# Loads on one queue interleaved with duplications, routing and table steps re-divided, and a new order of the first products

## The chip, the cores and the metric

One core of a Trainium2 chip runs the whole program. The metric is the device time of one execution in microseconds (us); smaller is better. The kernel uses TensorE (PE in the profile), VectorE (DVE), ScalarE (ACT), GpSimd (POOL), and the queue of SyncE (SP), which issues most DMAs.

## What is computed

One pre-norm transformer layer on 8 sequences of 512 tokens with 256 features: causal attention with 16 heads of 64, then a mixture of 8 experts with the two best per token.

```python
x = x + attention(layernorm(x), W_K, W_Q, W_V, W_O)      # 8 x 512 x 256
xt = layernorm(x).reshape(-1, 256)
gates = softmax(xt @ gate_w)
topk_g, topk_i = top_k(gates, 2)
tok_w = topk_g.sum(-1)                                    # weight of a token
sel = one_hot(topk_i).any(1)                              # its two experts
h = gelu(xt @ w1[e] + b1[e])                              # 256 -> 128
y = h @ w2[e] + b2[e]                                     # 128 -> 256
out = x + sum_e y[e] * sel[:, e] * tok_w
```

## The kernel before

Everything is float32. Matmul operands are split in a rounded part and a remainder ("hi" and "lo"): ScalarE copies a PSUM bank rounded, VectorE subtracts (k_hi and k_lo, q_hi and q_lo, z_part), and TensorE sums three products for one.

**Attention** runs over 8 batches of 16 heads; two heads are a pair and share a K and a Q product. For each head TensorE computes four score tiles (line 1342), VectorE adds the mask and takes minima (line 917), ScalarE exponentiates with row sums (line 658), VectorE takes reciprocals (line 929, two groups of two tiles), GpSimd divides (line 529; VectorE in the first two heads, which GpSimd spends on weight remainders, line 538), TensorE transposes, ScalarE copies the result, and TensorE multiplies with V. K of a pair lies in partitions 0 to 63 for one head and 64 to 127 for the other, and each half is copied to the other by two DMAs, `duplicate(pair)` (line 357), which SyncE issues when k_lo(pair) is done. The scores of a pair's first head wait for them and for q_lo(pair). Products of the next pairs, value tiles, output products, transposes of normalised tokens and router logits (the "units", line 63) are set between the heads by an order written out by hand; every engine follows its own program in that order and waits on semaphores.

**Start.** SyncE loads the first tokens and the weights. TensorE computes K and Q of pair 0, K of pair 1, then filler matmuls (keep_busy), the scores of head 0, the four value tiles of batch 0, Q of pair 1, the scores of head 1. SyncE's queue after duplicate(1) holds the token loads of batches 2 to 7 (line 378), the zero rows (385) and seven column writes (389) before duplicate(2).

**Routing.** Batches 0 to 5 are routed while the attention of two batches later runs: at its head 0 VectorE computes gates and comparisons, at head 1 eight small steps of `select`, each waiting for the one before, ahead of the reciprocals of head 1 (lines 1167 to 1169), at head 2 the places of the tokens; GpSimd then scatters tokens to their expert's region in DRAM. In the last batch `block_tables` (line 1072) works out in 23 small steps on VectorE, at heads 6 to 10, which blocks of 256 rows belong to which expert. At head 11 VectorE normalises batch 6 (line 882, its scaling is line 889). Expert weights are loaded and split in heads 10 to 15; GpSimd's remainders of the first weights are line 562, and SyncE loads the second weights into their place when each is done (line 418). ScalarE fills two masks for the transposed selection at head 12 (line 703).

**Grouped experts.** 31 blocks of 256 rows: load, transpose, up, gelu, down, weight, scatter. **Dense experts**: batches 6 and 7 go through all eight experts with a mask; `result` (line 1266) weights and adds the four token tiles, two in one PSUM bank and two in another, while the grouped results of batches 0 to 5 are collected. Two DMAs store the last batch.

## Time and profile before

| | us |
|---|---|
| median of 3 runs | 1050.35 (1048.74 to 1052.08) |
| the profiled execution | 1050.17 |
| its span, first to last instruction | 1048.4 |
| TensorE busy | 1015.0 |
| ScalarE busy | 776.3 |
| VectorE busy | 708.4 |
| GpSimd busy | 417.1 |

All engines work beside one another, so busy times don't add up. The mean granted clock of TensorE was 0.997, where 1.00 is 2.4 GHz. The chain that ended last is TensorE for 82% of the span, VectorE 8%, ScalarE 4%, GpSimd 2%, DMA 1%. In a view, a bracket at the end of a row gives the idle time of the engine before it and what released it. L1299 is a helper's line that stands for every split product.

### The profile page before, as it was taken

Reading aid. Unit: us, or ns where it says so; the run is one execution under the profiler, and the core shown is the slowest. Engines: PE = TensorE matmul, PEld = TensorE weight load, DVE = VectorE, ACT = ScalarE, POOL = GpSimd, SP = SyncE. Lnnn points to the kernel's source line nnn. Section 1 sums busy time; section 2 is a strip of 40 time slices with the busy share of each in tenths; the row PEclk is TensorE's granted clock in tenths of the full one; section 3 lists DMA queues with packets and bytes.
Section 4 is the critical chain, followed back from the end, with each engine's and each line's share of the span. In section 5 each row is a group of like instructions: output and inputs, shape, how many; then the busy total and the mean of one; then the engine's idle time right before and its main releaser. Section 6 shows DMA issues by size and latency. Waiting matters only on the chain.

```text
span 1048.4 us, 19715 instructions
## 1 busy us (share of the span) xinstructions
PE 1015.0 (97%) x6352; PEld 804.8 (77%) x6352; DVE 708.4 (68%) x2213; ACT 776.3 (74%) x1991; POOL 417.1 (40%) x688
## 2 busy tenths in 40 slices
PE   7899999999999999999999999999999999899998
PEld 4677777777877777778777777778777767699987
DVE  5666556677676667667676766776766678577657
ACT  5778877878787768686878778786877688846653
POOL 3332323332643254323533263326432544557730
PEclk9999999999999999999999999999999999999999
DMA  6811111111211122111211121112111432568556
GB/s 221 232 41 42 41 41 41 41 40 27 67 51 41 41 61 62 31 36 43 75 41 42 41 81 42 41 28 64 50 42 41 112 92 73 141 162 209 158 214 237
DMA packets 58581, 83.55 MB, mean 80 GB/s; under 512 B 19056, under 2 KB 45232, under 8 KB 57712
## 3 DMA queue, kind: packets, MB, share of 16 engines
q1 hardware_dynamic: 53200, 67.82, 24.6%
q0 software_dynamic: 5280, 14.47, 3.8%
q8 instruction: 52, 0.85, 0.3%
q14 instruction: 49, 0.40, 0.1%
HBM read 26.06 MB, written 22.62 MB: 46 GB/s over the span
## 4 chain that ended last, share of the span: by engine, by line
PE 82%; DVE 8%; ACT 4%; POOL 2%; issue 2%; DMA 1%; SPq 0%; DVEq 0%; ACTq 0%
PE aux_bank L1299 16%; PE kq_bank L1299 16%; PE sc_bank L1352 12%; PE z_bank L1384 12%; PE pt_bank L1366 11%; DVE s_sb L924 3%; PE pt_bank L1506 2%; ACT pt_sb L674 2%; PE sc_bank L1579 2%; DVE q_stk L913 2%; POOL s_sb L535 1%; PE kq_bank L1493 1%; PE sc_bank L1493 1%; PE sc_bank L1484 1%; PE aux_bank L1395 1%
## 5 line engine op out<-in xcount | busy, mean ns | idle before, releaser
L535 POOL TENSOR_SCALAR s_sb<-s_sb,row_inv 128x512 f32<-128x512 f32 x504 | 262.5, 539 | 510.7 <-DVE row_inv L933 509.1
L662 ACT ACTIVATE s_sb<-s_sb,neg_max 128x512 f32<-128x512 f32 (+3 forms) x512 | 282.0, 554 | 13.2 <-DVE neg_max L924 7.1
L924 DVE CUSTOM_DVE_ANT_0 s_sb<-sc_bank,mask 128x512 f32<-128x512 f32 (+3 forms) x512 | 220.4, 486 | 86.1 <-PE sc_bank L1352 85.6
L674 ACT ACTIVATE pt_sb<-pt_bank 128x512 f32<-128x512 f32 (+1 forms) x384 | 198.7, 518 | 59.0 <-PE pt_bank L1366 57.7
L1299 PE MATMUL kq_bank<-xnT,w_split 128*128 128x512 f32 x762 | 205.6, 405 | 2.8 <-DVE k_dup L903 1.8
L1366 PE MATMUL pt_bank<-ident,s_sb 128*128 128x128 f32 x1280 | 188.6, 278 | 16.8 <-ACT pt_sb L674 10.6
L1352 PEld LDWEIGHTS sc_bank<-k_dup,q_stk 128*128 128x128 f32 x1024 | 172.8, 190 | 27.7 <-issue 5.6
L1352 PE MATMUL sc_bank<-k_dup,q_stk 128*128 128x512 f32 (+3 forms) x1024 | 179.1, 318 | 3.2 <-issue 2.7
L1299 PEld LDWEIGHTS kq_bank<-xnT,w_split 128*128 128x128 f32 x762 | 134.1, 188 | 50.5 <-issue 13.8
L1366 PEld LDWEIGHTS pt_bank<-ident,s_sb 128*128 128x128 f32 x1280 | 140.0, 141 | 37.6 <-issue 22.9
L1384 PE MATMUL z_bank<-pt_sb,v_sb 128*64 128x512 f32 (+3 forms) x1024 | 166.4, 446 | 1.0 <-ACT pt_sb L674 0.7
L655 ACT ACTIVATE q_stk<-kq_bank 64x512 fp32r<-64x512 f32 x126 | 74.7, 593 | 72.7 <-PE kq_bank L1299 71.9
L933 DVE RECIPROCAL row_inv<-row_sum 128x2 f32<-128x2 f32 x256 | 41.8, 165 | 109.6 <-ACT s_sb L662 105.7
L1384 PEld LDWEIGHTS z_bank<-pt_sb,v_sb 128*64 128x64 f32 x1024 | 62.0, 136 | 55.4 <-issue 44.5
L1299 PE MATMUL aux_bank<-w_split,xnT 128*128 128x512 f32 x372 | 102.3, 410 | 0.3 <-ACT v_sb L638 0.3
L1299 PEld LDWEIGHTS aux_bank<-w_split,zT 128*128 128x128 f32 x744 | 90.0, 188 | 12.2 <-issue 12.2
L662 ACT ACTIVATION_READ_ACCUMULATOR s_sb<-s_sb,neg_max 128x1 f32 x512 | 97.9, 191 | 0.0
L1299 PE MATMUL aux_bank<-w_split,zT 128*128 128x256 f32 x744 | 95.9, 285 | 0.0
L903 DVE TENSOR_TENSOR k_dup<-kq_bank,k_dup 64x512 fp32r<-64x512 f32 x128 | 87.8, 686 | 1.5 <-ACT k_dup L648 0.6
L913 DVE TENSOR_TENSOR q_stk<-kq_bank,q_stk 64x512 fp32r<-64x512 f32 x126 | 86.8, 689 | 2.9
L648 ACT ACTIVATE k_dup<-kq_bank 64x512 fp32r<-64x512 f32 x128 | 75.9, 593 | 13.0 <-PE kq_bank L1299 11.6
L1299 PEld LDWEIGHTS aux_bank<-w_split,xnT 128*128 128x128 f32 x372 | 65.1, 188 | 22.5 <-issue 5.8
(212 smaller groups left out, 1066.8 us busy)
## 6 DMA issues: line engine op xcount, KB each, us to landing
k_dup<-k_dup SPq DMA_DIRECT2D x128, 256.0 KB
xnT<-grouped_x SPq DMA_DIRECT2D x31, 256.0 KB
x_sb<-x SPq DMA_DIRECT2D x8, 512.0 KB, 7.4
y<-x_sb SPq DMA_DIRECT2D x7, 512.0 KB, 4.1
v_sb<-token_y SPq DMA_DIRECT2D x3, 1024.0 KB, 7.0
grouped_x<-mask SPq DMA_DIRECT2D x8, 257.0 KB, 2.6
v_sb<-w SPq DMA_DIRECT2D x8, 256.0 KB, 3.6
w_split<-token_y SPq DMA_DIRECT2D x2, 1024.0 KB, 11.9
```

The lines of the kernel that those rows point to most:

```text
L535: last = pool.tensor_scalar(s, s, row_inv[:, head % 2, t:t + 1], 1.0, ALU.mult, ALU.mult)
L648: last = act.activation(k_dup[r, pair % 2, head, 0, :], kq_bank[r, :], ACT.Copy)
L655: last = act.activation(q_stk[r, pair % 2, head, :], q_bank[pair][r, :], ACT.Copy)
L662: act.activation(s, s, ACT.Exp, bias=neg_max[:, head % 2, t:t + 1], scale=-1.0, accum_out=row_sum[:, head % 2, t:t + 1]).then_inc(exp_done, 1)
L674: act.activation(pt_sb[:, pair % 2, head % 2, at:at + width], pt_bank[n % 2][:, 0:width], ACT.Copy)\
L903: last = dve.tensor_tensor(k_dup[r, pair % 2, head, 1, :], kq_bank[r, :], k_dup[r, pair % 2, head, 0, :].bitcast(F32), ALU.subtract)
L913: last = dve.tensor_tensor(q_stk[o, pair % 2, head, :], q_bank[pair][r, :], q_stk[r, pair % 2, head, :].bitcast(F32), ALU.subtract)
L924: dve.tensor_tensor_reduce(out=s_sb[:, head % 2, S_AT[t]:S_AT[t] + n], in0=sc_bank[unit][:, at:at + n], in1=mask[:, SEQ - n:SEQ], scale=-S ...
L1299: last = pe.matmul(out_ap, s, v, start=(n == 0), stop=(n == len(terms) - 1))
L1352: last = pe.matmul(sc_bank[unit][:, at:at + n], q_stk[:, pair % 2, head % 2, t * P:(t + 1) * P], k_dup[:, pair % 2, head % 2, part, 0:n], ...
L1366: last = pe.transpose(pt_bank[n % 2][:, at:at + P], s_sb[:, head % 2, col:col + P], ident[:, :])
L1384: last = pe.matmul(z_bank[64 * head:64 * head + 64, j * P:SEQ], v_sb[:, j, f:f + DH], pt_sb[:, pair % 2, head, PT_AT[j]:PT_AT[j] + n], sta ...
```

## The change

It has six parts.

- *First products.* Q of pair 1 goes to a bank of its own and is computed, with value tile 0, before the scores of head 0, in place of three filler matmuls. ScalarE and VectorE split K and Q of pair 1 ahead of the exponentials and the mask of head 0. ScalarE copies value tile 0 there too.
- *SyncE's queue.* The token load of batch b (2 to 7) comes right behind duplicate(b). The zero rows, one DMA before, become seven, each with its column write, behind duplicate(8) to duplicate(14).
- *Routing.* `select` at head 1 is divided: two steps before the reciprocals, six behind.
- *Tables.* The 23 steps go to heads 6 to 11 as 6, 2, 2, 3, 4 and 6, instead of 5, 5, 5, 5 and 3 at heads 6 to 10. At head 11 they stand before normalise_moe. SyncE waits for the whole table before it loads blocks.
- *Selection masks.* ScalarE fills them in blocks 2 and 4 of the grouped stage instead of at head 12.
- *Last result.* A semaphore (y_half) says that tiles 0 and 1 are complete; VectorE starts on them then and waits for all only before tiles 2 and 3.

```diff
--- before.py
+++ after.py
@@ -252,7 +252,7 @@
         z_bank = bank("z_bank")
...
 
-        q_bank = [pt_bank[0] if pair == 0 else kq_bank for pair in range(NPAIR * NB)]
+        q_bank = [pt_bank[pair] if pair < 2 else kq_bank for pair in range(NPAIR * NB)]
         up_bank = [kq_bank, pt_bank[0], pt_bank[1], z_bank]
...
         selT_bank = aux_bank
@@ -302,20 +302,20 @@
         got_sum, got_used = sem("got_sum"), sem("got_used")
...
         h_hi_ready, h_lo_ready = sem("h_hi_ready"), sem("h_lo_ready")
-        y_ready, res_ready = sem("y_ready"), sem("res_ready")
+        y_ready, y_half, res_ready = sem("y_ready"), sem("y_half"), sem("res_ready")
         selT_made, selT_ready = sem("selT_made"), sem("selT_ready")
...
         STATS_BESIDE, RSQRT_IN, NORM_IN, MXT_IN, LOGITS_BESIDE = (5, 6, 7), 5, (13, 14, 15, 16), (19, 21), 24
-        SELT_IN = 6
+        SELT_IN, SELT_ZERO_IN = 6, (2, 4)
         GATES_AT, SELECT_AT, SELT_AT = 0, 1, 3
...
 
-        TABLES_IN = (6, 7, 8, 9, 10)
+        TABLES_IN = {6: (0, 1), 7: (2,), 8: (3,), 9: (4,), 10: (5,), 11: (6, 7)}
 
...
         W1_LO_IN, W2_LO_IN = {11: (0, 1), 12: (2, 3)}, {13: (0, 1), 14: (2, 3)}
@@ -375,19 +375,23 @@
                   .then_inc(d_small, 16)
...
             duplicate(1)
-            for b in range(2, NB):
+
+            def load_tokens(b):
                 sp.dma_start(x_tiles(b, 0, NT).rearrange("p (t d) -> p t d", t=NT),
...
 
-            sp.wait_ge(pad_set, 1)
-            sp.wait_ge(const_set, 9)
             zeros = mask[:, 0:D + 1]
-            sp.dma_start(xs[NE * REGION:NROWS, 0:D + 1].rearrange("(s p) d -> p s d", p=P),
-                         zeros.unsqueeze(1).broadcast_to([P, SPARE_ROWS // P, D + 1])).then_inc(d_pad, 16)
-            for i in range(NE - 1):
+
+            def no_expert(i):
+
                 at = NE * REGION + i * GB
+                sp.wait_ge(pad_set, 1)
+                sp.wait_ge(const_set, 9)
+                sp.dma_start(xs[at:at + GB, 0:D + 1].rearrange("(s p) d -> p s d", p=P),
+                             zeros.unsqueeze(1).broadcast_to([P, 2, D + 1])).then_inc(d_pad, 16)
                 sp.dma_start(xs[at:at + GB, D + 1:D + 2].rearrange("(s p) d -> p s d", p=P),
                              free_route[:, 2 * i:2 * i + 2].unsqueeze(2), allow_slow_non_contiguous=True).then_inc(d_pad, 16)
+
             def pad(experts):
...
                 sp.wait_ge(tab_step, 1)
@@ -402,6 +406,10 @@
 
...
                 duplicate(pair)
+                if pair < NB:
+                    load_tokens(pair)
+                elif pair < NB + NE - 1:
+                    no_expert(pair - NB)
             pad(range(0, NE // 2))
...
             pad(range(NE // 2, NE))
@@ -442,7 +450,8 @@
                                      w1[a + 4 * i].rearrange("(c p) h -> p c h", p=P)).then_inc(d_w1_raw, 16)
...
             sp.wait_ge(d_scatter, 16 * 2 * NT * NS)
-            sp.wait_ge(d_pad, 16 * (3 * NE))
+            sp.wait_ge(d_pad, 16 * (2 * (NE - 1) + 2 * NE))
+            sp.wait_ge(tab_step, TAB_ALL)
             sp.wait_ge(kq_ready, 2 * NPAIR * NB)
...
                 load_block(j)
@@ -700,10 +709,6 @@
                     weight_hi(w2_raw[:, 2 * half:2 * half + 2, :], w_half(1, half), d_w2, 16 * NT, moe_w_hi)
...
                     weight_hi(b2_raw, b2s[0], d_b2, 16 * NT, moe_w_hi)
-                if b == NB - 1 and h == 12:
-                    for buf in range(2):
-                        act.activation(selT[buf].rearrange("p (a n) -> p a n", a=2),
-                                       mask[:, 0:SEQ // 2].unsqueeze(1).broadcast_to([P, 2, SEQ // 2]), ACT.Copy)
 
...
             for u in range(NC):
@@ -724,8 +729,11 @@
                             take_unit(unit)
...
                         z_part(pair - 2)
-                    if pair + 1 < NPAIR * NB:
+                    if pair + 1 < NPAIR * NB and head != 1:
                         (k_hi if h % 2 == 0 else q_hi)(pair + 1)
+                    if head == 0:
+                        q_hi(1)
+                        take_unit(("v0", 0, 0), start_bank[0])
                     for unit in behind_q:
...
                     if h % 2 == 1:
@@ -745,7 +753,7 @@
                     if h == 15 and b > 0:
...
                     if head == 0:
-                        for t in range(NT):
+                        for t in range(1, NT):
                             take_unit(("v0", 0, t), start_bank[t % 2])
...
                     prepare_experts(b, h)
@@ -811,6 +819,9 @@
                     block_weights(j + 2)
...
                     hidden(j + 1)
+                if j in SELT_ZERO_IN:
+                    act.activation(selT[SELT_ZERO_IN.index(j)].rearrange("p (a n) -> p a n", a=2),
+                                   mask[:, 0:SEQ // 2].unsqueeze(1).broadcast_to([P, 2, SEQ // 2]), ACT.Copy)
                 if j == SELT_IN + 1:
...
                 if j in NORM_IN:
@@ -1071,7 +1082,7 @@
 
...
 
-                done = [(1, 6, 11, 16, TAB)[part]]
+                done = [(1, 4, 7, 9, 11, 14, 18, TAB)[part]]
 
...
                     done[0] += 1
@@ -1098,28 +1109,31 @@
                     link(dve.tensor_scalar(limit, counts[:, 0:most], float(GB), None, ALU.mult))
...
                                            limit.unsqueeze(1).broadcast_to([P, NE, most]), ALU.is_gt))
+                if part == 1:
                     link(dve.tensor_reduce(blocks, over, AX.X, ALU.add))
                     link(dve.tensor_tensor(ahead, before[:, :, :], blocks.unsqueeze(1).broadcast_to([P, NE, NE]), ALU.mult))
-                if part == 1:
                     link(dve.tensor_reduce(first, ahead, AX.X, ALU.add))
+                if part == 2:
                     link(dve.tensor_tensor(end, first, blocks, ALU.add))
...
                                            block_no.unsqueeze(2).broadcast_to([P, NBLK, NE]), ALU.is_le))
+                if part == 3:
                     link(dve.tensor_reduce(owner, past, AX.X, ALU.add))
                     link(dve.tensor_tensor(past, past, blocks.unsqueeze(1).broadcast_to([P, NBLK, NE]), ALU.mult))
-                if part == 2:
+                if part == 4:
                     link(dve.tensor_reduce(passed, past, AX.X, ALU.add))
...
                     link(dve.tensor_scalar(passed, passed, float(GB), None, ALU.mult))
+                if part == 5:
                     link(dve.scalar_tensor_tensor(passed, owner, float(REGION), passed, ALU.mult, ALU.add))
                     link(dve.tensor_copy(tab_row, passed))
-                if part == 3:
                     link(dve.tensor_scalar(owner, owner, float(NE - 1), None, ALU.min))
                     link(dve.tensor_copy(tab_exp, owner))
+                if part == 6:
                     link(dve.tensor_scalar(hot[:, 0:1], channel, float(NE), None, ALU.subtract))
...
                     link(dve.scalar_tensor_tensor(block_hot, owner, hot[:, 0:1], past[:, :, 0], ALU.is_equal, ALU.add))
-                if part == 4:
+                if part == 7:
                     link(dve.tensor_scalar(past[:, :, 1], owner, 3.5, -15.0, ALU.is_gt, ALU.mult))
...
                     link(dve.tensor_copy(tab_slot, passed))
@@ -1151,11 +1165,14 @@
                             xnt_lo(unit)
...
                         z_part(pair - 2)
+                    if head == 0:
+                        k_lo(1)
+                        q_lo(1)
                     mask_and_max(head)
...
                             xnt_lo(unit)
-                    if pair + 1 < NPAIR * NB:
+                    if pair + 1 < NPAIR * NB and head > 1:
                         (k_lo if h % 2 == 0 else q_lo)(pair + 1)
...
                         take_logits(b - 1)
@@ -1165,8 +1182,10 @@
                         if b - 2 == NS - 1:
...
                     if h == 1 and 0 <= b - 2 < NS:
-                        select(b - 2)
+                        select(b - 2, 0)
                     invert(head, not divides_on_pool(b, h))
+                    if h == 1 and 0 <= b - 2 < NS:
+                        select(b - 2, 1)
                     if h == LOGITS_IN and b > 0:
...
                     if h == 3 and b < NB - 1:
@@ -1190,7 +1209,8 @@
                     if b == 0 and h == 8:
...
                     if b == NB - 1 and h in TABLES_IN:
-                        block_tables(TABLES_IN.index(h))
+                        for part in TABLES_IN[h]:
+                            block_tables(part)
                     if b == NB - 1 and h == 11:
...
 
@@ -1265,7 +1285,10 @@
 
...
 
-                dve.wait_ge(y_ready, NE * (m + 1))
+                if tiles[0] == 0:
+                    dve.wait_ge(y_half, m + 1)
+                else:
+                    dve.wait_ge(y_ready, NE * (m + 1))
                 for t in tiles:
...
                         x_tiles(NS + m, t, 1), y_bank[m][t // 2][:, (t % 2) * D:(t % 2) * D + D],
@@ -1288,7 +1311,8 @@
                     result(0, FIRST_RESULT_AT[n])
...
                     combine(*piece)
-            result(ND - 1, range(NT))
+            result(ND - 1, (0, 1))
+            result(ND - 1, (2, 3))
 
...
         def _(pe):
@@ -1305,7 +1329,7 @@
                 bank = q_bank[pair] if unit == 1 else kq_bank
...
                     pe.wait_ge(kq_lo, 1)
-                elif pair > 0:
+                elif pair > 1:
                     pe.wait_ge(kq_lo, 2 * pair + unit)
...
                               [([w[r][:, c, cols * P:(cols + 1) * P] for r in range(2)],
@@ -1424,15 +1448,18 @@
             pe.wait_ge(w_lo, 2)
...
             k_or_q(1, wk, 0)
-            keep_busy(3)
+            k_or_q(1, wq, 1)
+            pe.wait_ge(vo_lo, 1)
+            v_product(("v0", 0, 0), start_bank[0])
             for b in range(NB):
...
                     if head == 0:
-                        pe.wait_ge(vo_lo, 1)
-                        for t in range(NT):
+
+                        pe.wait_ge(kq_lo, 4)
+                        for t in range(1, NT):
                             need(pe, aux_free, t + 1 if t > 1 else 0)
...
                     if head > 0:
@@ -1469,7 +1496,7 @@
                         if unit[0] == "v0" and not runs_first(unit, h):
...
                             v_product(unit)
-                    if h % 2 == 0 and pair + 1 < NPAIR * NB:
+                    if h % 2 == 0 and 0 < head and pair + 1 < NPAIR * NB:
                         k_or_q(pair + 1, wq, 1)
...
                         k_or_q(pair + 2, wk, 0)
@@ -1578,6 +1605,8 @@
                     for i, j in ((0, 0), (0, 1), (1, 0)):
...
                                          stop=(e == NE - 1 and t % 2 == 1 and i == 1))
+                    if e == NE - 1 and t == 1:
+                        last.then_inc(y_half, 1)
                 last.then_inc(y_ready, 1)
```

## Rows read from the trace of the kernel before

**Rows 1.** The page, part 1: busy us (share of the span) and instructions of TensorE.
```profile
PE 1015.0 (97%) x6352; PEld 804.8 (77%) x6352; DVE 708.4 (68%) x2213; ACT 776.3 (74%) x1991; POOL 417.1 (40%) x688
```

**Rows 2.** Chain that ended last, 0 to 80 us: start us, us, what.
```profile
18.48 4.00 DMA k_dup<-k_dup
...
41.02 0.70 DVE k_dup L903
...
48.91 2.69 issue
51.60 2.58 PE sc_bank L1352 x8
54.17 1.36 PE pt_bank L1366 x8
...
59.74 1.21 PE sc_bank L1352 x8
60.96 0.90 PE pt_bank L1366 x8
```

**Rows 3.** Stretch: us, busy PE, PEld, DVE, ACT, POOL, then PEclk, DMA share, GB/s.
```profile
51.50:55.00 3.50, 3.40 (x13) 3.25 (x14) 1.97 (x9) 0.00 (x0) 0.00 (x0) 0.52 0.00 0
```

**Rows 4.** Timeline of SyncE's queue, 20 to 60 us: start us, us, what is issued.
```profile
27.73 6.60 SPq L379 DMA_DIRECT2D x_sb<-x  x6
...
35.79 10.16 SPq L389 DMA_DIRECT2D grouped_x<-route  x7
```

**Rows 5.** Waits of SyncE's queue: us in total, times, longest.
```profile
SPq L362 <- DVE k_dup L903: 576.5, 63, 14.2
```

**Rows 6.** The page, part 6, DMA issues: KB each, median us to landing.
```profile
x_sb<-x SPq DMA_DIRECT2D x8, 512.0 KB, 7.4
```

**Rows 7.** Timeline of all engines, 26 to 38 us: start us, us, instruction.
```profile
28.71 1.52 PE L1299 MATMUL z_bank<-w_split,xnT 128*128 128x512 f32 x6
...
32.57 1.18 ACT L655 ACTIVATE q_stk<-kq_bank 64x512 fp32r<-64x512 f32 x2
...
32.75 4.62 POOL L540 TENSOR_TENSOR w_split<-pt_sb,w_split 128x2048 fp32r<-128x2048 f32 x1 [12.46 <-ACT w_split L622]
...
36.04 1.61 DVE L940 TENSOR_SCALAR s_sb<-s_sb,row_inv 128x512 f32<-128x512 f32 x1
```

**Rows 8.** Timeline, batch 2, head 1 and the start of head 2.
```profile
254.49 0.19 ACT L662 ACTIVATION_READ_ACCUMULATOR s_sb<-s_sb,neg_max 128x1 f32 x1
...
256.15 0.23 DVE L933 RECIPROCAL row_inv<-row_sum 128x2 f32<-128x2 f32 x2
...
258.52 1.09 PE L1366 MATMUL pt_bank<-ident,s_sb 128*128 128x128 f32 x8 [0.62 <-POOL s_sb L535]
```

**Rows 9.** Timeline, last batch, heads 7 and 8, VectorE and TensorE.
```profile
854.97 0.20 DVE L1104 TENSOR_REDUCE xn<-xn 128x8 f32<-128x64 f32 x1
...
856.20 0.41 DVE L1108 TENSOR_REDUCE xn<-xn 128x31 f32<-128x248 f32 x1
856.64 0.42 DVE L1109 TENSOR_TENSOR xn<-xn 128x248 f32<-128x248 f32 x1
...
860.78 1.66 PE L1299 MATMUL kq_bank<-xnT,w_split 128*128 128x512 f32 x6 [1.31 <-DVE k_dup L903]
```

**Rows 10.** Timeline, last batch, head 11: the last tile of VectorE's scaling, and GpSimd.
```profile
882.88 1.37 DVE L889 TENSOR_SCALAR xn<-x_sb,mv_moe,rstd_moe 128x256 f32<-128x256 f32 x1
...
882.78 2.63 POOL L562 TENSOR_TENSOR w_split<-v_sb,w_split 128x512 fp32r<-128x512 f32 x2
```

**Rows 11.** Chain that ended last, 852 to 926 us.
```profile
881.48 2.77 DVE xn L889 x4
...
890.88 2.50 POOL w_split L562 x2
```

**Rows 12.** Timeline, 1042 us to the end.
```profile
1044.13 0.87 DVE L1270 SCALAR_TENSOR_TENSOR x_sb<-sc_bank,tok_w,x_sb 128x256 f32<-128x256 f32 x2 [1.78 <-PE aux_bank L1579]
1044.92 0.86 DVE L1270 SCALAR_TENSOR_TENSOR x_sb<-aux_bank,tok_w,x_sb 128x256 f32<-128x256 f32 x2
```

## Prediction

> **What bounds the kernel now.** The page comes first: TensorE is busy 97% of the span [rows 1], so time can go only where TensorE stands, runs at the lower clock, or waits at either end. The chain that ended last is read next, for pieces that are not TensorE's. Three places stand out. In the first pairs the chain leaves TensorE for 2.69 us before the scores of head 4, and the next scores take 2.58 us where those of head 5 take 1.21 [rows 2]; over 51.5 to 55 us the granted clock is 0.52, mostly the 1.2 GHz level, against 1.00 before that standstill [rows 3]. In the second head of six batches, transposes wait 0.62 us for GpSimd's division [rows 8]. From head 10 of the last batch to the first grouped block the chain alternates between VectorE, ScalarE, GpSimd and DMA [rows 10, 11]: there a delay of VectorE reaches the end even though TensorE has slack. Between these places TensorE runs almost without a gap, so a saving ahead of such a stretch is kept.
>
> **The standstill at 48.9 us.** SyncE's queue holds six token loads (6.60 us of issue), the zero rows and seven small route columns (10.16 us for those seven) between duplications 1 and 2 [rows 4]. Duplication 2 is issued at 46 us though its K was split at 41.7 [rows 2], and the scores of head 4 stand for it. The change lets duplication 2 go first. With a transfer of 4.00 us as duplication 0 had [rows 2] plus 0.6 us of issue it lands about 46.3 on the old clock, ahead of 48.9. The 2.69 us go. The slow clock goes with its cause: (2.58 - 1.21) + (1.36 - 0.90) = 1.83 us [rows 2]. What is late next is the K of pair 3, whose split waits for head 4's masks on VectorE; adding up VectorE's work I estimate 0.2 us. Gain: 4.3 us (bounds 2.7, if the clock falls anyway, and 4.5). Each load now costs its issue (6.60/6 = 1.1 us [rows 4]) just behind a duplication, and each pair of pad writes some 2.5 us; the next duplication waits for VectorE anyway, 576.5 us over 63 times, 9.2 us each [rows 5], and a load lands in 7.4 us [rows 6]. Cover: that wait. Price taken: nothing. Tokens of batch 2 are first read by its statistics in batch 1, a hundred microseconds later.
>
> **The start.** Q of pair 1 and value tile 0 are computed where three filler matmuls and a wait for duplication 0 stood; the first scores still start when that lands, at 22.5 us [rows 2]. VectorE splits K and Q of pair 1 before the first mask, which starts 0.1 us later. Behind the first scores there is one product fewer in the value sequence, and no Q product before head 1. The value tiles alternate between two banks, each waiting for ScalarE's copy, so the last tile ends one step earlier: about 1.4 us from the 1.52 us product [rows 7], less the 0.1, is 1.25 us for the rounding of the output weights. ScalarE also drops 1.18 us of Q rounding from this spot [rows 7], which would make 2.4 us. But GpSimd's 4.62 us subtraction of those weights runs from 32.75 to 37.37, and VectorE's scaling of head 1, begun at 36.04, took 1.61 us for a 128x512 tile and ended 0.28 us after the subtraction [rows 7]: it waited for GpSimd, not for ScalarE. That subtraction starts only 1.25 us earlier, so the 1.18 us are absorbed. Gain 1.25 us; bounds 1.25 and 2.4.
>
> The Trainium skill (SBUF — State Buffer, Who interferes with whom) says that VectorE in a two-port mode and GpSimd hold the shared port pair exclusively, the later one blocking until the other instruction ends. By that rule this gain is 1.25 us and without it 2.4; the trace agrees with the rule (the 1.61 us row).
>
> **Routing around the reciprocals.** At head 1 of batches 2 to 7 the eight selection steps run before head 1's reciprocals. The last row sum was ready at 254.68, the reciprocals came at 256.15, and the transposes waited 0.62 us [rows 8]. With two steps ahead and six behind, reciprocals start at about 254.7, GpSimd ends about 257.0 to 257.4 even if the later steps slow it, and the transposes can start at 257.9. Queued behind the six moved steps on VectorE: a z split and the next mask; both wait for ScalarE or have slack of some 0.5 us. The rank matmuls need the steps at 258.8, and they end by 257.3. Six times 0.62 is 3.7 us (bounds 0, if another wait follows, and 3.9).
>
> **Tables of the last batch.** Five steps at head 7 push the mask and K split of head 8, and TensorE waits 1.31 us [rows 9]. The change leaves two of the five there; the three that go take 0.20 + 0.41 + 0.42 plus three gaps of 0.03, or 1.1 us [rows 9]. Head 6 gets one more of 0.20 us, which fits in VectorE's idle time there. Gain 1.1 us (bounds 0.9, 1.3). Heads 8 to 10 keep two to four steps, where TensorE does not wait longer than 0.2.
>
> Head 11 gets six steps and had none. They stand before the layer-norm scaling of batch 6's tokens (881.48, 2.77 us), which is in the chain [rows 11], and VectorE has no gap behind it up to head 12's first reciprocal. Queued behind it: the output add, a z split, head 12's masks, the K split of pair 63, a reciprocal, and through it GpSimd's division, its subtraction at 890.88 and the second weights' loads [rows 11]. At 0.20 to 0.42 us a step [rows 9] six cost 1.2 to 2.5. They also fall on GpSimd's work: tile 4 of that scaling took 1.37 us and ended just after GpSimd's first subtraction, of a pair lasting 882.78 to 885.41 [rows 10]. Steps caught there wait likewise, and the four tiles then follow 885.4 quickly, ending near 886.9 instead of 884.25. I take 2.6 us lost, nearest to that row; bounds 1.2 and 2.9.
>
> **ScalarE's zeroing, and the end.** The two masks copied for the transposed selection leave head 12, where the DMA for the second weights decides a little later, and go to blocks 2 and 4, where TensorE is fully busy and ScalarE is not: nothing (bounds a loss of 0.6 and a gain of 0.3). The added wait for the tables on SyncE is over by then. At the end the two halves of the last result ran 1044.13 and 1044.92 [rows 12]; the first now starts as TensorE finishes its bank, 0.7 us earlier, the second right behind it. Gain 0.65 us (bounds 0.4, 0.8).
>
> **Sum.** 4.3 + 1.25 + 3.7 + 1.1 - 2.6 + 0 + 0.65 = 8.4 us. The profiled execution took 1050.17 us (span 1048.4 and 1.8 around it), 0.18 below the median of the runs; 1050.17 - 8.4 = 1041.8 us.
>
> **Rivals.**
> *Head 11's steps are cheap or off the chain.* For it: they are tiny, and TensorE is not what the chain waits for there. Against: the chain goes through exactly this VectorE row. It gives the 2.6 back: 1039.2 us. Chance 0.12.
> *No waiting between VectorE and GpSimd.* The start gains 2.4 and head 11 loses 2.3: 8.4 + 1.15 + 0.3 = 9.9, 1040.3 us. Against: the 1.61 and 1.37 us rows. Chance 0.13.
> *The clock falls in the last batch.* The K split's delay makes TensorE stand some 2 us near 889, where it did not; a fall there costs what it cost at the start, 1.83 us: 1043.6 us. Against: the chain there is not TensorE's. Chance 0.10.
> *A wait takes the place of one removed.* The duplication of pair 2 stays late, or the routing transposes wait for ScalarE's copies: about 4 us less gain, 1045.8 us. So also if the routing split does not do what it says. Chance 0.10.
> *Slower: token loads and pads delay the duplications behind them.* They share SyncE's queue. If a 512 KB load or a slow column write still holds the queue when the next K is split, heads wait as head 4 did, for 4.3 us each. Thirteen duplications now have such work ahead; two late ones eat the gain, and from three on it is slower: four give 1050.17 - 8.4 + 17.2 = 1059 us. Against: 7.4 us of landing within a period of about 14 us. Chance 0.04.
> The forecast has 0.51.
>
> **How the numbers follow.** Adding the other ends of the unknown costs to the forecast moves it by about 2.5 us either way; with the rivals but the slower one, and some of the fourth left outside, the range is 1038.8 to 1045.8 us. About 0.3% (3.15 us) is what a measurement can tell from no change: faster means below 1047.2. The first five cases are nearly all below it, but the fourth may lose twice: faster 0.89, same 0.07, slower 0.04.
>
> **What would show it.** No standstill over 0.5 us before head 4's scores, granted clock 1.00 from 45 to 60 us, duplication 2 issued right after the K split. VectorE's scaling of head 1 still long, ending behind GpSimd's subtraction, about 1.3 us earlier. Transposes after head 1 of batches 2 to 7 without a wait for GpSimd. A wait of TensorE for K under 0.4 us at head 8 of the last batch, and a new one of 1.5 to 2.4 us near the last Q product; the scaling at head 11 starting two to three microseconds behind its reciprocal. Wrong if duplications in batches 0 and 1 wait for the queue, or if the time from head 11 to the first block does not grow.

## The result, and the profile after

The changed kernel takes 1045.98 us (median of 10 runs, 1045.51 to 1047.71), the kernel before beside it 1050.28 (10 runs, 1048.55 to 1052.08). The ratio is 0.9963, 95% interval 0.9953 to 0.9972. That is faster by a little more than 0.3%, by 4.3 us, about half of the 8.4 us forecast, and 0.2 us above the upper end of the range. The profiled execution took 1045.51 us with a span of 1043.8; the profiled one of before took 1050.17 with 1048.4.

The page of the changed kernel, part 1, beside [rows 1]:

```profile
PE 1010.4 (97%) x6346; PEld 802.3 (77%) x6346; DVE 713.6 (68%) x2213; ACT 775.8 (74%) x1991; POOL 415.9 (40%) x688
```

TensorE's busy time fell by 4.6 us, partly fillers that are gone and partly work that no longer runs at the lower clock. The shares say nothing more; the difference has to be found place by place. I took the start of the scores of each of the 128 heads in both traces and looked at where the distance between them changes:

```
place                                        shift (us)   forecast
head 0, batch 0 (duplication 0 lands)          -0.40         -
head 0 to head 5, batch 0                      -5.74       -5.55
head 3 of batches 2 to 7, 0.05 each            +0.30       -3.7
head 8, batch 6                                +0.85         -
last batch, to head 11                         -1.28       -1.1
last batch, head 11 to head 13                 +2.08       +2.6
last batch, head 13 to the last dense part     +0.22        0
last result                                    -0.69       -0.65
sum                                            -4.6        -8.4
```

The shifts are differences between one execution of each kernel. All rows but two are near their forecast or small. The one of head 8 in batch 6 turns out below to be no effect of the change. The row of the routing steps is wrong by 4.0 us. Timeline of TensorE and VectorE in the changed kernel around it (start us, us, instruction, idle time before it and what ended it), first the transposes' side:

```profile
251.83 0.82 PE L1390 MATMUL pt_bank<-ident,s_sb 128*128 128x128 f32 x6
...
253.33 1.08 PE L1408 MATMUL z_bank<-pt_sb,v_sb 128*64 128x512 f32 x4
255.23 3.08 PE L1323 MATMUL aux_bank<-w_split,zT 128*128 128x256 f32 x24 [0.82 <-issue]
```

Then VectorE at head 2 in the same batch:

```profile
253.32 1.39 DVE L914 TENSOR_TENSOR k_dup<-kq_bank,k_dup 64x512 fp32r<-64x512 f32 x2
254.74 0.19 DVE L1057 TENSOR_TENSOR logit<-aux_bank,base 128x32 f32<-128x32 f32 x1
254.96 0.16 DVE L1060 TENSOR_TENSOR base<-base,aux_bank 128x8 f32<-128x8 f32 x1
255.16 0.19 DVE L1067 TENSOR_TENSOR logit<-logit,sel 128x32 f32<-128x32 f32 x1
```

The 0.62 us for GpSimd [rows 8] is gone from the transposes. TensorE now stands 0.82 us before the output product. Its bank is the one in which the rank matmuls left their sums, and the step that reads the last of them, L1060, ends at 255.12, behind a mask and a K split of 1.39 us. The groups of the middle of the run, 120 to 840 us (busy us, mean ns, idle before), show both for all six batches; this is the changed kernel:

```profile
L1390 PE MATMUL pt_bank<-ident,s_sb 128*128 128x128 f32 x1032 | 151.2, 277 | 7.5 <-ACT pt_sb L683 6.9
...
L1323 PE MATMUL aux_bank<-w_split,zT 128*128 128x256 f32 x624 | 80.2, 284 | 4.9 <-issue 4.9
```

No POOL stands among the releasers of the transposes, and the output products have 4.9 us, six times 0.82. "issue" says that the profile shows no releaser; that it is the semaphore of this VectorE step, which ends 0.11 us before the product starts, is tested below.

In the kernel before, the same step ended 0.52 us before its output product started:

```profile
260.63 0.16 DVE L1049 TENSOR_TENSOR base<-base,aux_bank 128x8 f32<-128x8 f32 x1
```

```profile
261.31 3.11 PE L1299 MATMUL aux_bank<-w_split,zT 128*128 128x256 f32 x24
```

In the last batch, TensorE's timeline at heads 8 and 12:

```profile
854.92 1.68 PE L1323 MATMUL kq_bank<-xnT,w_split 128*128 128x512 f32 x6 [0.40 <-DVE k_dup L914]
```

```profile
884.79 1.67 PE L1323 MATMUL kq_bank<-xnT,w_split 128*128 128x512 f32 x6 [1.19 <-DVE k_dup L914]
```

The wait of 1.31 us for K at head 8 [rows 9] is 0.40, and a new one of 1.19 has come at head 12, where 1.5 to 2.4 was forecast. The chain's subtraction at 890.88 [rows 11] starts at 887.08.

At the start the change does what was forecast. Chain that ended last, and the granted clock in two stretches (us, busy PE, PEld, DVE, ACT, POOL, then PEclk, DMA share, GB/s):

```profile
51.95 1.66 PE kq_bank L1323 x6
53.60 1.21 PE sc_bank L1376 x8
54.82 0.90 PE pt_bank L1390 x8
```

```profile
40.00:50.00 10.00, 10.00 (x63) 8.16 (x64) 7.10 (x28) 8.70 (x24) 4.12 (x8) 1.00 0.39 106
50.00:60.00 10.00, 9.85 (x57) 6.93 (x56) 5.65 (x22) 8.63 (x26) 4.33 (x9) 1.00 0.42 107
```

The standstill of [rows 2] is gone, the scores take 1.21 us from the first on, and the clock stays at the 2.4 GHz level where it was 0.52 [rows 3]. SyncE's queue, timeline and waits:

```profile
23.26 17.74 SPq L362 DMA_DIRECT2D k_dup<-k_dup  x4
41.05 0.61 SPq L380 DMA_DIRECT2D x_sb<-x  x1
```

```profile
SPq L362 <- DVE k_dup L914: 585.8, 63, 13.8
```

Duplication 2 ends its issue at 41.00 us, 1.1 us behind its K split, and the first token load follows it. The duplications still wait for VectorE and for nothing else [rows 5].

### The profile page after: what moved, and what is told of

It is laid out like the page before. It is cut to its first block, busy times and chain, and to the rows that moved or that the text cites. A ratio compares the mean times of both kernels' runs of the same rounds, so it can differ in the third digit from the quotient of the medians.

```text
span 1043.8 us, 19722 instructions
## 1 busy us (share of the span) xinstructions
PE 1010.4 (97%) x6346; PEld 802.3 (77%) x6346; DVE 713.6 (68%) x2213; ACT 775.8 (74%) x1991; POOL 415.9 (40%) x688
## 4 chain that ended last, share of the span: by engine, by line
PE 84%; DVE 6%; ACT 4%; issue 2%; POOL 1%; DMA 1%; SPq 0%; DVEq 0%; ACTq 0%
PE aux_bank L1323 17%; PE kq_bank L1323 17%; PE sc_bank L1376 13%; PE z_bank L1408 13%; PE pt_bank L1390 11%; DVE s_sb L935 2%; PE pt_bank L1533 2%; ACT pt_sb L683 2%; PE sc_bank L1606 2%; PE kq_bank L1520 1%; PE sc_bank L1520 1%; PE sc_bank L1511 1%; DVE q_stk L924 1%; PE aux_bank L1419 1%; PE aux_bank L1352 1%
```

## The experiments

Each time stands beside runs of the kernel before on the same chip, a group, and kernels of different groups are compared by their ratios. Four kernels ran in one group and can be compared directly: places first, steps unsplit, subtraction late and tables by head 10. Between groups the kernel before itself moved, from a median of 1048.48 us to one of 1050.44, so that a ratio across groups can miss by more than its interval says (2.8 us in one case below); the traces decide there.

**The routing steps.** Three kernels form a square with the changed one: steps split or not, the expert's places ahead of the K split or behind it.

Places ahead of the K split, in the changed kernel:

```
+                    if h == PLACES_AT and 0 <= b - 2 < NS:
+                        take_places(b - 2)
                     if pair + 1 < NPAIR * NB and head > 1:
                         (k_lo if h % 2 == 0 else q_lo)(pair + 1)
...
                     if h == PLACES_AT and 0 <= b - 2 < NS:
-                        take_places(b - 2)
                         slots(b - 2)
```

> The changed kernel with one reordering on VectorE: at head 2 of batches 2 to 7 the two steps that read the rank bank (take_places) stand before the K split instead of behind it. Theory A (the 0.62 us wait for GpSimd was replaced by a 0.82 us wait of the output product for that bank, which the K split holds up): those six waits fall below 0.2 us each, and the kernel is 3.5 to 4.9 us faster than the changed one, near 1042 us. Theory B (the divided routing gives nothing because VectorE, slowed by GpSimd, is late as a whole, whatever the order): six waits of similar size appear elsewhere and the time stays within 1 us of 1046.

Measured: 1041.16 us (1040.68 to 1041.26), ratio 0.9909 (0.9896 to 0.9923). TensorE's timeline in batch 2, then VectorE's:

```profile
253.51 1.08 PE L1409 MATMUL z_bank<-pt_sb,v_sb 128*64 128x512 f32 x4
254.52 3.10 PE L1324 MATMUL aux_bank<-w_split,zT 128*128 128x256 f32 x24
```

```profile
253.73 0.16 DVE L1060 TENSOR_TENSOR base<-base,aux_bank 128x8 f32<-128x8 f32 x1
253.81 1.38 DVE L914 TENSOR_TENSOR k_dup<-kq_bank,k_dup 64x512 fp32r<-64x512 f32 x2
```

The bank is free at 253.89, before TensorE wants it, and all six waits are gone. Each of these batches is 0.88 us shorter than in the changed kernel. So the K split ahead of the places is what made TensorE wait.

Steps all ahead of the reciprocal, as before the change, and nothing else undone:

```
                     if h == 1 and 0 <= b - 2 < NS:
-                        select(b - 2, 0)
+                        select(b - 2)
                     invert(head, not divides_on_pool(b, h))
-                    if h == 1 and 0 <= b - 2 < NS:
-                        select(b - 2, 1)
```

> The changed kernel with the selection steps of head 1 all before the reciprocals again, nothing else. Theory A (the split only exchanged one wait for another of the same size): within 0.7 us of the changed kernel's 1046.0, with six waits of 0.62 us for GpSimd back and the six before the output product gone. Rival (the split gained its 3.7 us and something else in the change lost as much): 1049.5 us or more.

Measured: 1046.27 us (1045.24 to 1047.32), ratio 0.9958 (0.9945 to 0.9972). The same as the changed kernel: the split was worth nothing. Its groups between 120 and 840 us:

```profile
L1388 PE MATMUL pt_bank<-ident,s_sb 128*128 128x128 f32 x1037 | 151.9, 277 | 10.9 <-ACT pt_sb L683 6.5 <-POOL s_sb L544 3.7
...
L1321 PE MATMUL aux_bank<-w_split,zT 128*128 128x256 f32 x624 | 80.4, 285 | 0.0
```

The 3.7 us for GpSimd are back and the wait at the output product is gone. One replaces the other. Beside the kernel with the places first, in the same group, this one takes 5.1 us more.

The K split is not the whole of the new wait: the moved steps also make VectorE late. VectorE in the changed kernel, a cast of the moved steps and the z split behind them, then the same two in this kernel:

```profile
249.53 0.52 DVE L1035 CAST xnT<-sel 128x8 fp32r<-128x8 f32 x1
251.07 0.69 DVE L956 TENSOR_TENSOR zT<-z_bank,zT 128x512 fp32r<-128x512 f32 x1
```

```profile
249.38 0.17 DVE L1035 CAST xnT<-sel 128x8 fp32r<-128x8 f32 x1
250.79 0.69 DVE L956 TENSOR_TENSOR zT<-z_bank,zT 128x512 fp32r<-128x512 f32 x1 [0.37 <-ACT zT L690]
```

In the changed kernel the last five of the eight steps (L1032 to L1037) lie beside GpSimd's division (248.77 to 250.83) and take 1.88 us; here GpSimd is idle beside them until 250.45 and they take 0.92. This trace is 0.20 us later as a whole, so the z split, and with it the masks, the K split and the places, come 0.48 us later in the changed kernel. I estimate from this that without VectorE's delay the wait for the bank would have been some 0.34 us in place of 0.82. No run separates the two.

Both edits together: places ahead of the K split, steps unsplit.

> The changed kernel with the routing steps put back behind the reciprocal of head 1 and, all the same, the expert's places ahead of the K split at head 2. Theory A (two waits in one place, of which the later counts: TensorE's 0.62 us for GpSimd's scaled scores and, behind it, the output product's for its bank; the places' step frees a bank that is not waited for while the 0.62 is there): no gain over the kernel with the steps put back alone, 1046.3, and the 0.62 us rows for GpSimd stay. Theory B (the places ahead of the K split are what the 0.88 us per batch come from, whatever stands at the reciprocal): 1041.2, as with both.

Measured: 1047.07 us (1044.84 to 1050.24), ratio 0.9985 (0.9973 to 0.9996). No gain. By the ratios it would even be 2.8 us slower than the kernel with the steps unsplit, which the traces don't show (spans of 1044.3 and 1045.2 us): that is how far a comparison across groups can miss. Its timelines, TensorE and VectorE:

```profile
252.63 1.09 PE L1389 MATMUL pt_bank<-ident,s_sb 128*128 128x128 f32 x8 [0.61 <-POOL s_sb L544]
```

```profile
254.00 0.19 DVE L1057 TENSOR_TENSOR logit<-aux_bank,base 128x32 f32<-128x32 f32 x1 [0.81 <-PE aux_bank L1430]
```

Placed first, the places' step only waits 0.81 us itself, for rank matmuls that stand behind the transposes. Up to 740 us this trace is within 0.3 us of the one with the steps unsplit. So the two edits are worth nothing one by one and 4.8 us together (six times 0.80, against the unsplit kernel): the path has two steps in a row, and the later of the two counts.

**The queue and the first products.** The kernel before with the SyncE queue part alone:

```
...
             for pair in range(2, NPAIR * NB - 5):
                 duplicate(pair)
+                if pair < NB:
+                    load_tokens(pair)
+                elif pair < NB + NE - 1:
+                    no_expert(pair - NB)
```

> The kernel before with the SyncE queue part alone: zero rows, token tiles and the loads behind them one by one between the duplications of the first eight heads; no first products, no moved routing steps, the old table order. Theory A (the standstill was the queue's own doing, independent of the rest): TensorE no longer waits over 4 us for the duplication of K around 18 to 45 us, no stretch ahead of 60 us shows a granted clock of 0.5, and the time is 4.3 us below the kernel before (2.7 to 4.5), some 1046. Theory B (the standstill goes only together with the first products, as the first scores would otherwise come too late to find their duplications landed): the time stays within 1.5 us of the kernel before.

Measured: 1046.59 us (1046.07 to 1048.61), ratio 0.9974 (0.9964 to 0.9984), 2.7 us below the kernel before. The scores of head 5 start 4.69 us earlier than before, those of head 0 0.37; so the standstill and its slow matmuls are worth 4.32 us between these two traces, without the first products: 2.86 up to head 4 and 1.44 to head 5. By head 15 of the last batch 2.87 is left: 0.5 us went at heads 8 and 9 of batch 6 (a scatter, below) and 1.33 between heads 13 and 15 of the last batch, where the granted clock is low for a longer time in this run (below); 0.94 come back behind head 15, and the spans differ by 3.8 us (1044.6 and 1048.4). Why the medians differ by only 2.7 (1.7 to 3.8 by the interval) stays open. The low clock of the last batch does not explain it: three of the twelve executions have a mean granted clock of 1.00 and take 1046.17 to 1046.77 us. In the kernel before, one of the 29 executions of this group and three of the 17 of another have 1.00 too (1047.50 to 1047.89 us), so the slow matmuls behind the standstill are not in every execution, and the edit can't give them back there.

The changed kernel without the first products, with fillers in their place:

```
...
-            k_or_q(1, wq, 1)
-            pe.wait_ge(vo_lo, 1)
-            v_product(("v0", 0, 0), start_bank[0])
+            keep_busy(3)
...
```

> The changed kernel with the second pair's Q and the value tile back behind the first scores, filler matmuls in their place. Theory A (the first products fill TensorE's wait and so are worth the 1.25 us forecast, at most 2.4): 1047.2 to 1048.4 against 1046.0 of the changed kernel. Theory B (VectorE's and GpSimd's work sets the pace of the first heads, so what TensorE does ahead of it is hidden): within 0.5 us of the changed kernel, 1045.5 to 1046.5.

Measured: 1047.81 us (1046.35 to 1050.96), ratio 0.9988 (0.9977 to 0.9999), 2.6 us above the changed kernel by the ratios, with intervals of about one us either side. The trace is sharper: from head 0 to head 6 it loses 1.43 us, first 2.66 at head 1, of which 1.20 come back by head 3. The 1.43 are the edit's; the rest of the 2.6 is not shown to be. The profiled execution took 1050.04 us, 2.2 above its own median, and lost 3.90 between heads 13 and 15 of the last batch.

What takes the 1.2 us at head 3 is VectorE beside GpSimd. VectorE and GpSimd in the changed kernel:

```profile
33.00 3.27 DVE L951 TENSOR_SCALAR s_sb<-s_sb,row_inv 128x512 f32<-128x512 f32 x2
```

```profile
31.07 4.59 POOL L549 TENSOR_TENSOR w_split<-pt_sb,w_split 128x2048 fp32r<-128x2048 f32 x1 [11.17 <-ACT w_split L631]
```

The two tiles take 3.27 us and end 0.6 us behind the subtraction. The test keeps the subtraction away from the scaling with one wait:

```
             weight_lo(2)
+            pool.wait_ge(p_ready, 4)
             weight_lo(3)
```

> The changed kernel, with GpSimd's subtraction of the output weights held until VectorE has scaled head 1. Theory (VectorE's scaling of head 1, 3.27 us for two tiles, waits for GpSimd's running instruction): the scaling takes about 0.8 us, the transposes of head 1 lose their 1.66 us wait, and 1.5 to 2.1 us are gained, 1044.1 us. Rival (the scaling is slow for another reason, or the start is held by ScalarE): nothing gained, within 0.5 us of 1046.0, or slower if ScalarE then waits for the subtraction at head 3.

Measured: 1044.58 us (1044.4 to 1046.89), ratio 0.9948 (0.9934 to 0.9961). VectorE in this run:

```profile
33.04 0.82 DVE L952 TENSOR_SCALAR s_sb<-s_sb,row_inv 128x512 f32<-128x512 f32 x2
```

0.82 us in place of 3.27 for the same two tiles. By head 3 the run is 1.8 us ahead of the changed kernel and by head 5 1.2: the subtraction, now at 35.02 to 39.59, delays GpSimd's next division. In the same group this is 1.7 us less than the kernel with the steps unsplit, which is as fast as the changed one.

**The tables.** Steps 4 to 7 one head earlier each, so that none is left for head 11:

```
-        TABLES_IN = {6: (0, 1), 7: (2,), 8: (3,), 9: (4,), 10: (5,), 11: (6, 7)}
+        TABLES_IN = {6: (0, 1), 7: (2,), 8: (3, 4), 9: (5,), 10: (6, 7)}
```

> The changed kernel with no table steps at head 11: heads 6 to 10 get 6, 2, 5, 4 and 6. Theory (the six steps at head 11 took 3.85 us on VectorE in front of the chain and cost 2.0 to 2.5 us): the K wait of 1.19 us before the last Q product is gone, and 1.5 to 2.3 us are gained, 1044 us; up to 0.8 of the 2.4 may come back at head 10. Rival (head 11's steps are off the chain, what was lost there is DMA and GpSimd time): within 0.5 us of 1046.0.

Measured: 1044.55 us (1043.47 to 1045.61), ratio 0.9944 (0.993 to 0.9958). Head 11 to head 13 takes 13.98 us, as in the kernel before (13.98), against 16.06 in the changed one. The steps that now stand at head 10 cost 0.43 us there. VectorE at head 11, first in the changed kernel, then in this one:

```profile
876.27 0.29 DVE L1137 TENSOR_SCALAR xn<-xn 128x31 f32<-128x31 f32 x1
876.59 1.24 DVE L1138 SCALAR_TENSOR_TENSOR xn<-xn 128x31 f32<-128x31 f32 x1
877.87 1.18 DVE L1139 CAST counts<-xn 128x31 int32<-128x31 f32 x1
879.08 1.38 DVE L900 TENSOR_SCALAR xn<-x_sb,mv_moe,rstd_moe 128x256 f32<-128x256 f32 x4
```

```profile
875.37 2.77 DVE L900 TENSOR_SCALAR xn<-x_sb,mv_moe,rstd_moe 128x256 f32<-128x256 f32 x4
```

Two steps of 31 columns took 1.24 and 1.18 us beside GpSimd's two subtractions (876.46 to 879.01), and the scaling, which used to lie beside them, then took 1.38 in place of 2.77. The six steps cost VectorE 3.85 us (875.23 to 879.08) and give 1.39 back.

**The clock in the last batch.** In most profiles the granted clock falls to 0.50 somewhere between 885 and 910 us. Time at 0.50 (from windows of 5 us: twice the share that is missing to 1.00), and the time from the scores of head 13 to those of head 15. The last column is the time from the scores of head 13 to the start of the last dense products. The kernel before stands here three times, with the two further profiles below:

```
kernel                        us at 0.50    head 13 to 15    13 to last dense
before                            3.4           11.90           151.96
before, second profile            3.4           12.51           152.64
before, third profile             0.0           11.46           151.81
changed                           3.4           11.74           152.18
places first                      6.8           13.78           152.74
steps unsplit                     6.8           14.73           154.25
tables by head 10                 6.9           14.06           153.17
subtraction late                  6.8           13.25           153.09
queue alone                       6.8           13.23           152.36
first products undone            10.2           15.63           155.24
last result undone                6.8           13.18           152.70
places first, steps unsplit       6.8           13.95           153.09
three repairs                     3.5           12.15           151.84
three repairs again               6.9           13.27           152.64
```

So these heads take up to 4 us more in one kernel than in another, for no edit at that place; of one and the same kernel, the last two lines show 3.5 and 6.9 us, the first three 0 and 3.4. About 1 us of it comes back behind head 15. By the last dense part profiles with no stretch of 3.4 us or with one take 151.8 to 152.2 us, but for the second of before (152.6); those with two take 0.4 to 2.3 us more than the first of before, the one with three 3.3.

The table counts from 870 us on. In the second profile of before the clock also fell from 861.7 to 865.2, behind the wait for K at head 8; the product there took 2.68 us in place of 1.66 [rows 9]:

```profile
861.39 2.68 PE L1299 MATMUL kq_bank<-xnT,w_split 128*128 128x512 f32 x6 [1.30 <-DVE k_dup L903]
```

So one execution of before has 6.9 us in its last batch as well. Of the eleven profiles of kernels with the new queue order nine stand at 6.8 or more. Whether the change makes the longer stretches likelier can't be told from one profile of each, but every execution has its mean granted clock on record. The ten of the changed kernel have 0.9977 on average; I estimate 4.8 us at 0.50 from that (twice the missing share of the span). The nine of before in the group of four kernels named above have 0.9963, 7.7 us, of which 3.4 belong to the standstill [rows 3]: 4.3 for the rest. The four other kernels of that group come to 5.0 to 8.8 us. That is no clear sign that the change lengthens it. What one stretch more costs shows in the ten executions of the changed kernel: seven have 0.998 and take 1045.51 to 1046.53 us, three have 0.997 and take 1047.13 to 1047.71. Parts are therefore compared by heads of the trace, not by total times.

In all fourteen TensorE waits 0.85 to 0.87 us for GpSimd at head 14, shortly ahead. The test puts three filler matmuls into that wait, on top of the three repairs below:

```
+                    if b == NB - 1 and h == 14:
+                        for _ in range(3):
+                            pe.matmul(kq_bank[:, :], ident[:, :], mask[:, :], start=True, stop=True)
                     if head > 0:
                         transposes(head - 1, (0, 1))
```

> The kernel with the three repairs, and three filler matmuls of 512 columns into an idle bank of TensorE ahead of head 13's transposes in the last batch, where it waits 0.86 us. In all runs the granted clock falls to 0.50 in this batch some microseconds behind that wait, for 3.4 or 6.8 us. Theory A (the wait of 0.86 us is what the clock falls for): no stretch between 875 and 915 us below 1.00, head 13 to head 15 in some 10.5 us instead of 12.15, and 1.5 to 2 us less, 1035.5 to 1036 against 1037.4. Theory B (the fall has another cause in the batch, or is there whatever TensorE does): the stretch of 0.50 is still there and the time is 1037 to 1038, or up to 1 us more if the fillers delay the transposes.

Measured: 1038.07 us (1037.19 to 1038.69), ratio 0.9897 (0.9882 to 0.9912). TensorE's timeline, with the logits behind the transposes:

```profile
883.96 2.79 PE L1469 MATMUL kq_bank<-mask,ident 128*128 128x512 f32 x6
886.58 1.04 PE L1392 MATMUL pt_bank<-ident,s_sb 128*128 128x128 f32 x8
```

No window from 870 to 915 us is below 1.00, and three of the five executions have a mean clock of 1.00, where none of the eight without fillers has. The time is no better: my expectation counted three matmuls, each of them is two instructions, and 2.79 us where 0.86 were free put the transposes back by as much as the clock gave. So with one:

> The kernel with the three repairs and one filler matmul (two instructions of 0.46 us, 0.93 us together) where the run before had three (six instructions, 2.79 us), so that the wait of 0.86 us is just filled. Theory A (the idle 0.86 us is what the clock falls for, and three fillers gave back what they won): no stretch at 0.50 between 875 and 915 us, head 13's transposes at most 0.2 us later than without fillers, and 1.2 to 1.8 us less than the same kernel without fillers in this job. Theory B (it takes more than two instructions of filling): the stretch at 0.50 is back for 3.4 or 6.8 us, and the two kernels differ by under 0.5 us.

Measured: 1038.48 us (1037.45 to 1039.21), ratio 0.9888 (0.9872 to 0.9905). TensorE's timeline with one filler:

```profile
884.12 1.07 PE L1468 MATMUL kq_bank<-mask,ident 128*128 128x512 f32 x2
885.14 1.09 PE L1392 MATMUL pt_bank<-ident,s_sb 128*128 128x128 f32 x8
...
891.40 1.09 PE L1392 MATMUL pt_bank<-ident,s_sb 128*128 128x128 f32 x8 [0.46 <-POOL s_sb L544]
...
896.37 1.09 PE L1392 MATMUL pt_bank<-ident,s_sb 128*128 128x128 f32 x8 [1.18 <-POOL s_sb L544]
898.31 0.44 PE L1392 MATMUL pt_bank<-ident,s_sb 128*128 128x128 f32 x2 [0.85 <-ACT pt_sb L684]
```

Its windows (us, PE busy, PEclk, DMA share, GB/s):

```profile
895.00:900.00 5.00, 2.72 (x16) 1.00 0.41 118
900.00:905.00 5.00, 4.34 (x19) 0.66 0.23 57
```

The fall beside head 14 is gone and head 15's scores start 2.1 us earlier than in the unfilled kernel of the same group. Nothing of it is left: TensorE then stands for GpSimd and ScalarE for 0.46, 1.18 and 0.85 us, and the clock falls there, at 900 us. Neither of my two theories said that. In these heads VectorE, ScalarE and GpSimd set the pace, and a faster TensorE only waits.

**The last result, and the repairs together.** The last result of all four tiles behind one wait:

```
...
-            result(ND - 1, (0, 1))
-            result(ND - 1, (2, 3))
+            result(ND - 1, range(NT))
```

> The changed kernel with the last result taken from all four tiles behind one wait, as before. Theory A (the tail behind the last product is halved by the change): 0.65 us above the changed kernel, 1046.6. Theory B (the last result's store sets the end and hides it): no difference.

Measured: 1047.67 us (1046.6 to 1050.37), ratio 0.9988 (0.9977 to 0.9999). The ratio is 2.6 us above that of the changed kernel, more than the edit can be: its profile is already 0.43 us late at head 0 and loses 1.45 more between heads 13 and 15, places that the edit does not touch, and the comparison is across groups. From the start of the last dense products (1039.40 and 1038.46) to the end of the span it takes 6.00 us against 5.31, 0.69 more; that part is the edit's. The time alone does not settle a term of this size.

Places first, subtraction late and tables by head 10 together:

> The changed kernel with the three repairs together: the low half of the fourth weight split on GpSimd only behind the first four products, expert tables in the steps of heads 6 to 10 so that none is left for head 11, and the expert's places ahead of the K split at head 2 of each batch. Theory A (three separate terms that add: 4.8 + 1.4 + 1.4 as each alone gave): 1038.4. Theory B (the table move and the places share VectorE's slack, or the granted clock of the last batch is low for a longer stretch in all three, which is then counted only once): 1038.5 to 1041, no lower than the places alone, 1041.2, if the slack is wholly shared.

Measured: 1037.21 us (1036.85 to 1037.48), ratio 0.9882 (0.9863 to 0.9901). Once more:

> The kernel with the three repairs once more, beside the one with one filler on the same chip: 1037.2 to 1037.9 again, ratio 0.988 to the kernel before, with a stretch at 0.50 of 3.4 or 6.8 us in the last batch.

Measured: 1037.67 us (1036.97 to 1038.15), ratio 0.9881 (0.9864 to 0.9897). The three add up as far as the times can tell: the ratio times 1050.28 is 1037.8, and the single ones promised 1038.4. This version is 8 us better than the changed kernel and 12.5 better than the one before. The page of the first of the two runs:

```profile
span 1035.4 us, 19723 instructions
...
PE 1009.8 (98%) x6346; PEld 801.4 (77%) x6346; DVE 709.8 (69%) x2213; ACT 775.9 (75%) x1991; POOL 417.8 (40%) x688
```

**The scatter at head 8 of batch 6.** The changed kernel lost 0.85 us there, for a VectorE step that waited for a scatter to land:

```profile
733.09 1.38 DVE L889 TENSOR_SCALAR xn<-x_sb,bn_mv,rstd 128x256 f32<-128x256 f32 x4 [1.38 <-DMA grouped_x<-xn,index]
```

That wait stood in all kernels with the new queue order, 1.04 to 1.40 us, the one with the queue part alone among them, and not in the profile of before. That looked like a cost of the queue's order, so the kernel before was profiled twice more:

> The kernel before, profiled again. In all thirteen profiles of kernels with the new queue order, one with nothing but it included, VectorE's normalisation in head 7 of batch 6 waits 1.04 to 1.40 us for a scatter to land, and the scores of head 8 come some 0.4 to 0.9 us later; in the one profile of the kernel before that wait is not there. Theory A (the new queue order brings it): no such wait here again, and heads 3 to 9 of batch 6 take as long as in the first profile. Theory B (a scatter lands late in most executions of any of these kernels, and the first profile of the kernel before was the exception): a wait of 1.0 to 1.4 us, and head 8 later by 0.4 to 0.9 us.

> The kernel before, profiled a third time, for the same two theories, and for the granted clock in the last batch: 3.4 us at 0.50 in the first profile. If the length of that stretch varies from run to run of one kernel, one of these two profiles shows 6.8 or 10.2 us and some 1.5 to 3 us more between the scores of heads 13 and 15.

Measured: 1052.76 and 1050.75 us, one execution each; the clock of the last batch was at 0.50 for 6.9 us in the first, with the stretch at 861.7, and for none in the second. VectorE in the two:

```profile
738.70 1.39 DVE L878 TENSOR_SCALAR xn<-x_sb,bn_mv,rstd 128x256 f32<-128x256 f32 x4 [1.35 <-DMA grouped_x<-xn,index]
```

```profile
738.84 1.39 DVE L878 TENSOR_SCALAR xn<-x_sb,bn_mv,rstd 128x256 f32<-128x256 f32 x4 [1.13 <-DMA grouped_x<-xn,index]
```

The wait is the kernel's own, in 15 of 16 profiles, and the first profile was the exception. Head 8 is 0.72 and 0.48 us late here. The 0.85 us of the table above are no effect of the change, and thirteen profiles on one side against a single one on the other had proved nothing. The standstill before head 4 stands in all three profiles of before (head 4 at 51.4 to 51.8 us).

## Why the prediction was half wrong

**The standstill: right between the traces.** 4.3 us forecast, 4.32 with the queue part alone, clock at 1.00, duplication 2 issued behind its split. That the two agree so closely is in part luck: up to head 4 2.86 us came where 2.5 were forecast, behind it 1.44 where 1.83 were. The medians show 2.7 of it, for a reason that stays open. The rival in which loads delay the duplications behind them did not come: no duplication waited for anything but VectorE.

**The start: right in mechanism, 0.2 us off.** 1.25 forecast, 1.43 in the trace without the first products. That the gain would be cut by VectorE standing beside GpSimd's subtraction was the choice between 1.25 and 2.4, and the 3.27 and 0.82 us rows decide it: the scaling begins at 33.00 and ends at 36.27, 0.6 us behind the subtraction. The Trainium skill (SBUF — State Buffer, Who interferes with whom) says that of a VectorE instruction in a two-port mode and a GpSimd instruction the later one is blocked until the other ends. The rows agree, though no run shows which mode this scaling uses. The rival "no waiting between VectorE and GpSimd" fell here.

**Routing around the reciprocals: this is the step that failed.** It said "Six times 0.62 is 3.7 us (bounds 0, if another wait follows, and 3.9)" and "Queued behind the six moved steps on VectorE: a z split and the next mask; both wait for ScalarE or have slack of some 0.5 us." The list of what is queued stopped one step too early. Behind the mask come a K split of 1.39 us and then the places' two steps, and the second of those frees the bank of the output product. When the transposes and the rank matmuls move forward, that product comes forward too and meets its bank still held. Before the change the bank was free 0.52 us ahead of the product, and the transposes' wait had given it that time; without it the product comes some 0.8 us earlier. The slack was wrong too: the steps took 1.88 us beside GpSimd's division where they had taken 0.92, and what is queued behind them came 0.48 us later. The prediction let the steps slow GpSimd, but not GpSimd the steps. Measured: +0.3 in place of -3.7 us, and -5.0 (0.05 - 0.88, six times) once the places went ahead of the K split. The wait once removed was worth 0.83 us a batch, more than the 0.62 of its row. The bound of 0 was in the text; that it was the likelier end was to be had from the trace of before: 0.52 us of margin at the bank, less than what the product was to come forward. The rival "a wait takes the place of one removed" (1045.8 us, chance 0.10) describes what happened, with the wrong wait named.

**Tables: right in sign, both sizes off a little.** 1.1 forecast to head 11 and 1.3 measured; 2.6 forecast as the loss of head 11 and 2.08 measured (16.06 - 13.98). VectorE's own delay was 2.46 us net, and TensorE made 0.4 of it good. The rival that puts these steps off the chain fell with the run without them, which won 2.08 back at that place.

**ScalarE's zeroing and the end: right for the end, the zeroing untested.** The last result gave 0.69 against 0.65. From head 13 to the last dense part 0.22 us were lost where nothing was forecast, within the bounds of 0.6. No run has the zeroing back at head 12 alone, so what its move did is not shown; two profiles of the same kernel differ by as much there (152.64 and 151.81 us for before).

**The balance.** Forecast without its routing term, and with the 0.3 us lost in its place: 8.4 - 3.7 - 0.3 = 4.4 us, against 4.3 by the medians. The other misses are small and go both ways: 0.2 more at the start, 0.2 at the tables and 0.5 less at head 11, then 0.2 lost up to the dense part. So the agreement of 4.4 and 4.3 is closer than the terms deserve. What is left under them is the low clock of the last batch, up to 3 us in single executions. The rival "the clock falls in the last batch" (chance 0.10) is half of that: the fall is there, but in the kernel before too, and it stands behind GpSimd's division at head 14, not the K split of head 12 as that rival had it. The mean clocks give no clear sign that it is longer in the changed kernel.

The range was too narrow for its own bounds as well. It says that the other ends move the forecast "by about 2.5 us either way", but the routing term alone moves it by 3.7, and all terms at their slow ends by 6.7. With the routing term at 0, an end that the text itself allows, the sum gives 1045.5 us.

## What to carry to other kernels

When a wait is removed from the chain, follow what moves forward behind it, up to the next thing that it shares with a slower queue: here a PSUM bank, held by a small step that stood behind a large one. The margin of that step is in the trace of before, and it has to be larger than what is to come forward. Steps that move onto a stretch where GpSimd works can take longer there. A step that frees a bank for the bound engine goes ahead of large work that only produces. And where the end of a kernel varies by 3 us with the granted clock, weigh small edits by the distance between two points of the trace, not by the total.

## What the runs showed of the hardware

- A VectorE instruction on 31 columns can take 1.24 us beside a GpSimd subtraction of 128x512, where its neighbours of the same size took 0.29 to 0.45. A cast of 128x8 took 0.52 us beside GpSimd's division, 0.17 with GpSimd idle. Moving the small steps off it gave the time to the next large one (1.38 to 2.77 us): the blocking is moved, not saved.
- The granted clock fell to the 1.2 GHz level for 3.4 to 10.2 us in the last batch behind a wait of 0.86 us, and did not in the two profiles where that wait was filled, though with one filler it fell 15 us later. The wait alone is not the whole cause: the third profile of the kernel before has it (0.85 us) and stays at 1.00. A little later TensorE stood 1.00, 0.79 and 0.73 us with three fillers, and 1.20, 0.83 and 0.69 in that third profile, and the clock stayed at 1.00; with one filler it stood 1.18, 0.85 and 0.90 there and it fell. What tells these apart is open.
- A filler matmul on f32 operands is two instructions of 0.47 us (2.79 for six), which has to be counted against the hole it fills.
